# Both feed-forward stages of a two-layer transformer kernel rewritten, the attention loop written out

### Which function is being tuned?

```python
# layer 0, feed-forward ("ffn0"), h = modulated layernorm(x + gate * y)
x = x + g_mlp * (relu(h @ W_up.T) @ W_down.T + (h @ W_expert) * route)   # route from the top 2 of 8 logits
# layer 1, attention: 32 query heads of 8, 8 kv heads, 1024 tokens, softmax
q, k, v = h @ Wq + bq, h @ Wk + bk, h @ Wv + bv
x = x + g_attn * (softmax(q k^T / sqrt(8)) v @ Wo + bo)
# layer 1, feed-forward ("ffn1"): 8 experts of width 176, top 2 of 8
comb = softmax weights of the two best experts, zero elsewhere             # (tokens, 8)
hid = silu(h @ w_gate) * (h @ w_up) * repeat(comb, 176)                    # 8 * 176 = 11 * 128 rows
x = x + g_mlp * (hid @ w_down)
```

### What does the change do?

ffn0 becomes a pipeline over eight pairs of tiles (256 rows), written out: in each of 12 steps every engine works on up to five pairs, each at a different stage. The layer norms' scaling moves from VectorE to ScalarE, the feed-forward gate is multiplied into the weights by GpSimd, and the first two bfloat16 parts of q and k are written by ScalarE. The attention's hardware loop is written out for all 16 units. During its units 1 and 2 the weights of ffn1 are loaded, and GpSimd multiplies the gates into them and adds the gated bias to x. ffn1 is written out; tiles are taken in pairs, the next iteration's front (projection of the attention output, layer norm, routing) stands between the gate and up products of the present one, and the weights of the experts are spread as three bfloat16 parts, stacked in 24 rows, in one bfloat16 product. The diff, cut:

```diff
 # ffn0, order of one step on three engines (s = 0..11; tail(s, d) is true while pair s - d exists)
+            def contract(p):                       # TensorE; the gate is in exp_b and down_b
+                pe.wait_ge(relu, p + 1)
+                for t in range(2):
...
+                        pe.matmul(de_ps[t][:, 256:512], h["a"][q][:, k, t * P:(t + 1) * P], exp_b[b][:, k, :], ...)
+                        mm = pe.matmul(de_ps[t][:, 0:256], up[q][:, k, t * P:(t + 1) * P], down_b[b][:, k, :], ...)
+            for s in range(PAIRS + 4):             # TensorE
+                turn("a", s - 1); turn("b", s - 3); contract(s - 2); expand(s - 1); project(s - 3)
+            for s in range(PAIRS + 4):             # ScalarE
+                modulate("a", s - 1, ...); modulate("b", s - 3, ...); middle(s - 4); norm("a", s)
+                logits_out(s - 1); relu_out(s - 1); odds(s - 1); norm("b", s - 2); evict(s - 3)
+            for s in range(PAIRS + 4):             # VectorE
+                residual(s); remainder(s - 4); mixture(s - 2); last_part(s - 4); choose(s - 1); weigh(s - 1); values(s - 3)
+            def mixture(p):                        # VectorE, two operations a tile where four stood
+                    dve.scalar_tensor_tensor(tmp[q][t][:], de_ps[t][:, 256:512], route[q][:, t:t + 1], rows(p, t), ALU.mult, ALU.add)
+                    dve.tensor_tensor(rows(p, t), tmp[q][t][:], de_ps[t][:, 0:256], ALU.add).then_inc(x2, 1)
 # attention
-            for u in range(BUF):
-                body(u, u, True, u >= 1, u >= 2)
-            with eng.Fori(0, (UNITS - BUF) // BUF) as j:
-                for p in range(BUF):
-                    body(j * BUF + (BUF + p), p, True, True, True)
-            for u in range(UNITS - (UNITS - BUF) % BUF, UNITS + 2):
-                body(u, u % BUF, u < UNITS, u <= UNITS, True)
+            for u in range(UNITS + 2):
+                body(u, u % BUF, u < UNITS, 1 <= u <= UNITS, u >= 2)
+                if u == 1:
+                    sh.f1.load(sp, A)              # all ffn1 weights, DMA
+                if u == 2:
+                    sh.f1.fold(pool, sh)           # GpSimd: gates into w_o, b_o, w_d; x += gated b_o
 # ffn1, TensorE
-                    pe.matmul(bank[f % 2][:], expand[:, f * P:(f + 1) * P], comb_t[:], start=True, stop=True).then_inc(mm_c, 1)
+                pe.matmul(bank[f % 2][:], wt.expand[:, f * P:(f + 1) * P], comb_t[:], start=True, stop=True).then_inc(mm_c, 1)
                                                    # wt.expand and comb_t: 24 rows, BF16
+                for f in range(2, FT):
+                    spread(it, f)
+                    gate_up(it, f)
+                    if more:                       # f == 2, 3, 5: turn_attended, project_attended, turn_normed of the next first pair
+                        ...                        # f == 6: its route; f == 6, 7, 9: the same of the second pair
+                route(b)
+                contract(it, 1, range(EARLY)); contract(it, 0, range(EARLY))      # EARLY = FT - 2
+                pe.wait_ge(hd, (it + 1) * FT)
+                contract(it, 1, range(EARLY, FT)); contract(it, 0, range(EARLY, FT))
+                pe.wait_ge(lg, 2 * it + 4)
+                contract(it, 2, range(FT)); contract(it, 3, range(FT))
```

More of the change, by code:

```diff
@@ L1316 @@
 PARTS = 3
-SPLITS = 2 * PARTS - 2
+PAIRS = NT // 2
+PER_B = PAIRS // B
+ROW = 5 * P
 def ffn0_phase(nc, A, sh, sem):
@@ new lines, in ffn0_phase @@
+        lv_ps = ctx.enter_context(nc.psum_tensor("f0_lv", [P, 512], F32))
+        (loaded, fold, vinit, v_one, gated, x1, lg_ps, lg, mm_up, relu, tops, gaps, ex, rt, mm_de, moe, x2, mm_q, mm_v, qk_sb,
+         first_sb, rest, mid_sb, last_sb, v_sb, stored) = (
+            sem("f0_" + n) for n in ("loaded", "fold", "vinit", "vone", "gated", "x1", "lgps", "lg", "mmup", "relu", "tops", "gaps", "ex", "rt",
+                                     "mmde", "moe", "x2", "mmq", "mmv", "qksb", "first", "rest", "mid", "last", "vsb", "stored"))
@@ new lines, in ffn0_phase, with batch, chunk, rows @@
+        st, mv, var, neg, pw, sft, nrm, trn, hid = (
+            {k: sem(f"f0_{n}{k}") for k in "ab"} for n in ("st", "mv", "var", "neg", "pw", "sft", "nrm", "trn", "hid"))
+        block = ctx.enter_context(nc.Block())
+        ident = sh.masks[:, 0:P]
+        def batch(p):
+            return p // PER_B
+        def chunk(p, t):
+            return 2 * (p % PER_B) + t
+        def rows(p, t):
+            return sh.x[:, chunk(p, t), batch(p), :]
+        def tail(s, d):
+            return 0 <= s - d < PAIRS
@@ L1379, in _ @@
+            sp.wait_ge(stored, 16 * 4 * PAIRS)
         @block.vector
         def _(dve):
[L1381 to L1422, removed]
-                                             ALU.mult, ALU.add).then_inc(moe, 1)
[L1424 to L1459, removed]
@@ L1460, in _, with statistics @@
-            iterations(dve, NT // W, iteration)
-            dve.wait_ge(v_sb, 2 * NT)
+            def statistics(k, p, done, n):
+                q = p % 2
+                for t in range(2):
+                    dve.wait_ge(done, n + t + 1)
+                    if p >= 2:
+                        dve.wait_ge(mv[k], 2 * (p - 2) + t + 1)
+                    dve.bn_stats(stats[k][q][t][:], rows(p, t)).then_inc(st[k], 1)
+                for t in range(2):
+                    wait_apart(dve, sh, st[k], 2 * p + t + 1)
+                    if p >= 2:
+                        dve.wait_ge(nrm[k], p - 1)
+                        dve.wait_ge(sft[k], p - 1)
+                    dve.bn_aggr(mean_var[k][q][:, t, :], stats[k][q][t][:]).then_inc(mv[k], 1)
@@ new lines, in residual, with choose @@
+            def residual(p):
+                q = p % 2
+                for t in range(2):
+                    dve.tensor_tensor(yg[q][t][:], sh.y[:, chunk(p, t), batch(p), :], sh.gate[:, 0, 0, batch(p), :], ALU.mult).then_inc(gated, 1)
+                for t in range(2):
+                    dve.wait_ge(gated, 2 * p + t + 1)
+                    dve.tensor_tensor(rows(p, t), rows(p, t), yg[q][t][:], ALU.add).then_inc(x1, 1)
+                statistics("a", p, x1, 2 * p)
+            def choose(p):
+                q = p % 2
+                wait_apart(dve, sh, lg, p + 1)
+                for t in range(2):
+                    dve.max(top[q][:, t, :], logits[q][:, t, :]).then_inc(tops, 1)
+                dve.wait_ge(tops, 2 * p + 2)
+                if p >= 2:
+                    dve.wait_ge(ex, p - 1)
+                dve.tensor_tensor(gap[q][:], top[q][:, :, 1:2], top[q][:, :, 0:1], ALU.subtract).then_inc(gaps, 1)
@@ new lines, in mixture @@
+            def mixture(p):
+                q = p % 2
+                dve.wait_ge(rt, 4 * p + 4)
+                for t in range(2):
+                    dve.wait_ge(mm_de, 2 * p + t + 1)
+                    dve.scalar_tensor_tensor(tmp[q][t][:], de_ps[t][:, 256:512], route[q][:, t:t + 1], rows(p, t),
+                                             ALU.mult, ALU.add).then_inc(moe, 1)
+                    dve.wait_ge(moe, 2 * p + t + 1)
+                    dve.tensor_tensor(rows(p, t), tmp[q][t][:], de_ps[t][:, 0:256], ALU.add).then_inc(x2, 1)
+                statistics("b", p, x2, 2 * p)
@@ new lines, in scale @@
+            def scale(b):
+                for dst, src in ((down_b[b], w_down), (exp_b[b], w_exp)):
+                    pool.tensor_tensor(dst[:], src[:], sh.gate[:, 0, 1, b, :].unsqueeze(1).to_broadcast([P, KT, DIM]), ALU.mult).then_inc(fold, 1)
+            pool.memset(minus[:], -1.0).then_inc(vinit, 1)
+            pool.wait_ge(vinit, 1)
+            for s in range(PAIRS + 2):
+                if tail(s, 0):
+                    spread("a", s)
+                if s == 0:
+                    pool.wait_ge(loaded, 176)
+                    scale(0)
+                    pool.memset(sh.v_aug[:], 0.0).then_inc(vinit, 1)
+                    pool.wait_ge(vinit, 2)
+                    pool.memset(sh.v_aug[:, :, :, HD:HD + 1], 1.0).then_inc(v_one, 1)
+                if s == 1:
+                    for b in range(1, B):
+                        scale(b)
+                if tail(s, 2):
+                    spread("b", s - 2)
@@ L1501, in _, with norm, modulate @@
-            iterations(act, NT // W, iteration)
+            def norm(k, p):
+                q = p % 2
+                act.wait_ge(sft[k], p + 1)
+                if p >= 2:
+                    act.wait_ge(trn[k], p - 1)
+                for t in range(2):
+                    ins = act.activation(normed[k][q][:, t, :], rows(p, t), ACT.Identity, scale=rstd[k][q][:, t:t + 1],
+                                         bias=shift[k][q][:, t:t + 1])
+                ins.then_inc(nrm[k], 1)
+            def modulate(k, p, layer, half_of_layer, reader):
+                q, b = p % 2, batch(p)
+                act.wait_ge(trn[k], p + 1)
+                if p >= 2:
+                    for s, v in reader:
```

(345 more changed lines are left out.)

583 lines of the change are left out of this document (302 added, 281 removed).

### What did one profiled run look like?

One profiled execution on the slowest core, in us unless ns is written; L12 is line 12 of the kernel. 1 busy time (PEld: TensorE's weight loads), 2 busy tenths in 40 slices (PEclk: granted clock), 3 DMA queues, 4 the chain that ended last, 5 costly groups with the idle time before them and its releaser, 6 DMA issues. The chain is left out here.

```text
span 4312.6 us, 97405 instructions
## 1 busy us (share of the span) xinstructions
PE 3955.9 (92%) x29300; PEld 2214.5 (51%) x29300; DVE 3379.6 (78%) x7312; ACT 3000.0 (70%) x9812; POOL 998.7 (23%) x1600
## 2 busy tenths in 40 slices
PE   5699999999999999999999999965599999996999
PEld 4366666666666666666666666654223223232455
DVE  4788888888888888888888888845688778782333
ACT  0588888888888888888888888831077667674211
POOL 1133333333333333333333333311000000000211
PEclk7899999999999999999999999976699999998999
DMA  2110111110110101101111111000110000001000
GB/s 77 38 36 25 35 30 30 35 34 30 35 30 30 35 25 39 35 25 35 30 30 37 33 30 35 25 12 19 32 15 16 17 17 21 16 8 45 5 5 10
DMA packets 146521, 120.11 MB, mean 28 GB/s; under 512 B 55873, under 2 KB 122945, under 8 KB 146002
## 3 DMA queue, kind: packets, MB, share of 16 engines
q1 hardware_dynamic: 146386, 118.45, 9.6%
HBM read 74.45 MB, written 6.29 MB: 19 GB/s over the span
## 5 line engine op out<-in xcount | busy, mean ns | idle before, releaser
L1783 ACT ACTIVATE probs<-s_ps 128x512 f32<-128x512 f32 x1024 | 556.6, 598 | 288.1 <-PE s_ps L1717 281.9
L1855 DVE TENSOR_REDUCE row_max<-m_ps 128x1 f32<-128x1024 f32 x512 | 607.6, 1216 | 112.0 <-PE m_ps L1706 112.0
L1002 DVE SCALAR_TENSOR_TENSOR conv<-raw,taps,conv 128x512 f32<-128x512 f32 x768 | 550.3, 745 | 0.0
L1239 POOL TENSOR_TENSOR gated<-o,z_silu 128x512 f32<-128x512 f32 x128 | 162.3, 1268 | 1604.0 <-DVE o L1109 1591.2
L540 PE MATMUL bank<-h_res,w_qkv 128*128 (+1 forms) x1024 | 510.5, 622 | 11.7 <-DMA w_qkv<-in_L_attn_W_qkvz 8.8
L1058 DVE COPY_PREDICATED z_neg<-block_masks_sb,bank 128x512 f32<-128x512 int32 x512 | 374.5, 732 | 145.2 <-PE bank L618 135.3
L879 ACT ACTIVATE r_blk<-bank 32x128 f32<-32x128 f32 x1536 | 405.4, 264 | 13.4
L1717 PE MATMUL s_ps<-q_rows,k_rows 99*128 99x512 bf16 x1024 | 317.5, 387 | 34.8 <-issue 20.9
L1706 PE MATMUL m_ps<-k_rows,q_rows 96*128 96x512 bf16 x1024 | 286.6, 396 | 42.0 <-DMA k_rows<-ones_row 30.1
L1717 PEld LDWEIGHTS s_ps<-q_rows,k_rows 99*128 99x128 bf16 x1024 | 98.8, 97 | 359.2 <-ACT probs L1783 224.1
L715 PE MATMUL bank<-w_out,o_t 128*128 (+1 forms) x1024 | 277.8, 394 | 0.8 <-ACT o_t L928 0.8
(11 more groups left out here) (263 smaller groups left out, 8646.6 us busy)
## 6 DMA issues: line engine op xcount, KB each, us to landing
h_in<-h_res SPq DMA_DIRECT2D x128, 256.0 KB, 2.6
decay<-gate_sums SPq DMA_DIRECT2D x128, 256.0 KB, 3.4
q_rows<-qk_rows SPq DMA_DIRECT2D x288, 32.0 KB
w_qkv<-in_L_attn_W_qkvz SPq DMA_DIRECT2D x16, 512.0 KB, 3.7
w_z<-in_L_attn_W_qkvz SPq DMA_DIRECT2D x16, 256.0 KB, 2.8
w_out<-in_L_attn_W_out SPq DMA_DIRECT2D x16, 256.0 KB, 3.3
wmod<-in_L_wmod SPq DMA_DIRECT2D x2, 1536.0 KB, 8.1
qk_rows<-qk_parts SPq DMA_DIRECT2D x16, 192.0 KB, 2.2
```

Of the source, the lines that this page charges most:

```text
L1002: dve.scalar_tensor_tensor(conv[j][:, a], src, w, conv[j][:, a], ALU.mult, ALU.add).then_inc(dve_conv, 1)
L1783: act.activation(probs[slot % 2][:, h, :], ring(u, p, ("s", slot, h))[:], ACT.Exp, scale=float(HD) ** -0.5).then_inc(exp, 1)
L1855: dve.tensor_reduce(row_max[hq][:, t % 16:t % 16 + 1], m_ps[t % 2][:], AX.X, ALU.max).then_inc(red, 1)
```

### How long did it take before?

| quantity | value |
|---|---|
| median time (three runs) | 4306.17 us (4306.15 to 4310.77) |
| the profiled execution: its own time, its span | 4314.4 us, 4312.6 us |
| busy share PE, DVE, ACT, POOL | 92%, 78%, 70%, 23% |
| mean granted TensorE clock | 0.953 of full speed |
| instructions in all | 97405 |

### What was expected?

It took overlapped ffn0 to go by its fullest engine and ffn1 to be bound by TensorE. Savings of 80 (ffn0), 23 (attention) and 52 us (ffn1) made 155 us less: 4151 us, between 4110 and 4200.

### Faster or slower?

The kernel now needs 4.8% less time.

The kernel takes 4098.48 us (4097.16 to 4099.43) against 4306.31 (4306.15 to 4310.77): ratio 0.9515, 95% interval 0.9498 to 0.9531, 208 us less. The profiled execution of after has a span of 4095.4 us, 217.2 less than the one of before, which at 4314.4 us was longer than every timed run of its kernel. So the differences between the two traces add up to some 9 us more than the medians differ by; where they probably lie is told with the last experiment.

| stretch | before | after | difference |
|---|---|---|---|
| ffn0: first residual add to the attention's first product | 228.4 us | 123.9 us | -104.5 |
| attention: to its last output copy | 831.4 | 785.6 | -45.8 |
| front of ffn1: to its first gate product | 38.9 | 18.3 | -20.6 |
| rest of ffn1: to the end | 346.8 | 300.2 | -46.6 |

A forecast was written before the change was run, and what follows sets the result against it.

The forecast's parts named there:

- a step of 14 to 15 us: Ffn0: eight pipeline steps of this length, part of a stage of about 155 us, 80 us less than before.
- The work of a pair: Ffn0: some 56 records of at most 0.23 us, 12 us of TensorE a pair, and 9 us of VectorE.
- an allowance for hand-overs: Ffn0: hand-overs inside a step and a clock under full, allowed for in steps of 14 to 15 us.
- filling, draining and loads: Ffn0: 25 us for filling and draining the pipeline and 12 us of loads, beside the eight steps.
- The low clock: Ffn0 before the change: a granted clock of only 0.67 to 0.69, with no engine full.
- the stops of the loop: Attention: TensorE waits 7 us for instructions at each of three loop turns, 20.9 us in all, gone when written out.
- slow running after them: Attention: TensorE runs slowly just after each stop; with the stops, 23 us less when written out.
- The wait for weights: Ffn1: TensorE's wait of 18.2 us for the weights goes, nearly all of it on the path.
- The spread: Ffn1: 47.6 us in float32 becomes 44 bfloat16 products at 0.31 us, 14 us, so 34 us less.
- The closed gaps: Ffn1: gaps between iterations close a little; with a shorter first front, 2 us in sum.
- The loads and GpSimd's multiplications during the attention: Attention: the loads and GpSimd's work fall into idle queues and cost at most a few us.

The follow-up runs named there:

- the last experiment: The kernel before the change with only the early load of ffn1's weights, during unit 1 of the attention: 4288.4 us against 4304.1, ratio 0.9965.

### Why the prediction fell short

It forecast 4151 us, 155 less than before, with a range from 4110; measured were 208 less, below the range. The mechanisms that it named were right, but a step of the new ffn0 was sized too long, and two savings were left out or nearly so: the slow body of the attention's loop, and the gaps between the products of ffn1. Of the 217 us between the two traces, ffn0 gave 104.5 (forecast 80), the attention 45.8 (23), ffn1 67.2 (52 to 54). The main cause of the outcome is the overlap of pairs in ffn0: with the pairs run one after another and all else left, the kernel took 4260.2 us in place of 4098.5.

**Ffn0: a step of 14 to 15 us was too long.** The work of a pair was put at 12 us of TensorE, from 56 products of 0.23 us, and an allowance for hand-overs and for a clock under full was added. Steady steps took 10.3 us, by the starts of the residual adds. A pair had 64 products, and TensorE did 126 in 20 us, 0.16 us for one and 10.2 for a pair, so the work itself was less and the allowance was worth nothing. Eight such steps are 82 us where 116 were forecast; filling, draining and loads took 41 where 37 were. TensorE was busy for 20.00 of 20 us at a granted clock of 1.00, where before it was busy for 50 to 77% at 0.67 to 0.69. The low clock was read as a property of the stage; it came with the idle time. Run one pair at a time, TensorE was busy for 47 to 63% of each window, the clock was 0.58 to 0.71, and a pair took 32 to 36 us. The iterations before the change go the same way: in two traces of that same code they took 54.8 us where the clock was 0.64 to 0.66, and 49.3 to 49.8 us where it was 0.70 to 0.77. In the second of these traces the whole ffn0 took 216.5 us in place of 228.4, against which the saving is 93 us and not 104.5; both are over the forecast. By the Trainium skill ("TensorE: Matmul & The Clock Gate", "Part 1: The HAM clock gate") an idle array runs at 1.2 and a busy one at 2.4 GHz. The traces agree in their ends, 1.00 in the full windows and 0.50 at the start of the attention, where TensorE had just stood still (before the change; window, its width, busy PE, PEld, DVE, ACT, POOL, clock, DMA share, GB/s):

```profile
3095.00:3110.00 15.00, 12.65 (x26) 1.86 (x26) 13.50 (x12) 0.00 (x0) 0.00 (x0) 0.50 0.27 43
```

**Attention: only the stops of the loop were counted, and too low.** The forecast took 20.9 us of TensorE's waits for its instructions and 2 for slow running after them. In the trace of before, the half units around the stops were 28 us longer in all, and nearly all of the rest of the 45.8 us, some 17, is a slow body that the forecast did not have. With the loop put back on all engines the kernel took 32 us longer and its attention 37: 16 to 17 us are the slow body, a half unit in 24.2 us in place of 23.5, and 20 the stops. The slow body is VectorE's, as with VectorE alone written out a half unit took 23.5 us again and 17.7 us of the 32 came back. Its writes at addresses from registers (the place of an output depends on the turn) take 0.87 us for four, begun 0.42 us late, where fixed ones take 0.48, and each time a score product waits for the PSUM bank that they read. The sign was in the trace of before: TensorE waited for these writes in the loop, and it got through 551 products in 100 us there, where the written-out units ran 619 in 110 us, or 563 in 100 (columns as above):

```profile
3140.00:3250.00 110.00, 108.97 (x619) 34.04 (x618) 95.56 (x125) 82.89 (x153) 1.44 (x2) 1.00 0.11 17
3250.00:3350.00 100.00, 97.45 (x551) 30.20 (x549) 85.73 (x111) 73.97 (x137) 1.44 (x2) 1.00 0.07 19
```

The stops are TensorE's for the most part: with TensorE alone written out they fell from 20 us to 5.5. The Trainium skill ("Runtime: NRT & Kernel Launch", "Instruction fetch mechanics") says that a taken branch whose target lies outside the two pages held must wait for a transfer of the target page. The trace agrees in that TensorE stopped for 6.6 to 7.2 us at each of the three turns before the change and never in the written-out attention after it. The attention of before was still 8.7 us longer than that of the run with the loop back, where a stop was 3.5 us. All of this lies in the stops, 28 us against 20; why they were longer is open.

**Ffn1: one term was right, two were wrong in opposite directions.** The wait for weights was put at 18.2 us: the early load alone took 17.3 us off the front and made the old kernel 15.7 us faster. The spread was put at 34 us: in float32 again it cost 23.3 us. Its busy time did fall by 33 us, but 9 of that became idle time of TensorE, which now waits for the other engines. The closed gaps were put at 2 us together with a shorter front: with the float32 spread, the stretch behind the first gate product still was 22 us shorter than before the change (324.5 against 346.8), 18 of them because TensorE's idle time there fell from 26 to 8 us. In front of the down products TensorE waits 0 us after the change, and waited 7.0 before. No run separates what in the new order closed the gaps, the front moved between the gate products or the split down products.

The loads and GpSimd's multiplications during the attention were expected to cost at most a few us: one half unit of 23.9 in place of 23.5 us is all that shows there, though GpSimd was busy for 30 of 40 us.

### What carries over to other kernels?

A granted clock read from a stage that idles says little of the stage after its gaps are closed (here 0.67 to 0.69 became 1.00): size the new stage with the durations of a stage that runs full. For a hardware loop, compare the time of one unit of work in the loop with one outside it, engine by engine; the stops at the turn are only part of its price. And a cut on the bounding engine may pay less than its busy time: 33 us less work for TensorE gave 23 us here, as the other engines could not follow, so look for what it will wait for next.

### What did the runs show of the hardware?

- The stop at a turn of the loop is TensorE's for the most part: 20 us over three turns with all engines in the loop, 5.5 with TensorE written out. Its length was not fixed: TensorE stood still for 6.6 to 7.2 us in one kernel and for 3.5 in another with the same loop text.
- Four VectorE writes of 128x32 with addresses from registers spanned 0.87 us, with fixed addresses 0.48, though one takes 0.19 and 0.18. The fixed ones overlap, as four times 0.18 is more than 0.48; the others don't.
- A bfloat16 product of 24 rows and 512 columns took 16.2 us for 44 of them, and the same 44 in float32 took 48.9 us, in 88 records.
